# Transposing DMAs for the key and value tiles of an attention and FFN kernel

### Which function is being tuned?

```python
# x: (4, 4096, 2048) float32
def layernorm(x): return (x - mean(x)) / sqrt(var(x) + 1e-5)

def attn(x):                       # 16 query heads, 4 key/value heads, DH = 128
    q = rmsnorm((x @ Wq).reshape(b, s, 16, 128), q_gamma)
    k = rmsnorm((x @ Wk).reshape(b, s, 4, 128), k_gamma)
    v = (x @ Wv).reshape(b, s, 4, 128)
    scores = einsum('bqhd,bkhd->bhqk', q, repeat(k, 4)) * 128 ** -0.5   # causal
    out = einsum('bhqk,bkhd->bqhd', softmax(scores), repeat(v, 4))
    return out.reshape(b, s, 2048) @ Wo + x

def ffn(x):                        # weights rounded to fp8 (e4m3), 6144 wide
    fuse = silu((x @ gate_w) * gate_scale) * ((x @ up_w) * up_scale)
    return (fuse @ down_w) * down_scale

x = x + attn(layernorm(x))
x = x + ffn(layernorm(x))
```

### What was edited?

The normalised rows are transposed by DMAs of the sync queue from `xn` (three buffers in place of two) straight into `XT`; TensorE's transposes and the copies out of PSUM are gone, with their semaphores. In the first tile, keys and values are accumulated in four parts, each after its quarter of the weights. GpSimd asks for the identity and the mask after Wk and Wv, and for the first slices of Wq after the keys of the first tile. The two stores of a finished tile (`xnd`) come at other steps. In the FFN, the gate and up weights for the second half are asked for at four steps of the first down projection in place of two.

```diff
-    xn = [sb(f"xn{i}", D, BF16, (168 + 4 * i) * KB) for i in range(2)]
+    xn = [sb(f"xn{i}", D, BF16, at_kb * KB) for i, at_kb in enumerate((168, 172, 182))]
...
         def _(sp):
+            def load_x(n):
+                r = 4 * tile_of(n // 4) + n % 4
+                if n >= 3:
+                    sp.wait_ge(d_apply, n - 2)
+                sp.dma_start(out=xrow[n % 3][:, :], in_=x[r * 128:(r + 1) * 128, :]).then_inc(x_in[n % 3], 16)
+
+            def transpose(n):
+
+                u, i = divmod(n, 4)
+                sp.wait_ge(d_apply, n + 1)
+                if u >= 3:
+                    sp.wait_ge(t_v, 4 * (u - 2))
+                if u in (4, 6):
+                    sp.wait_ge(xs_out[0 if u == 4 else 1], 16)
+                dst = XT[u % 3][:, :].rearrange("p (dc t) -> p dc t", dc=DC)
+                sp.dma_start_transpose(out=dst[:, :, i * 128:(i + 1) * 128], in_=xn[n % 3][:, :]).then_inc(xt_in[i], 16)
+
+            for n in range(3):
+                load_x(n)
...
             for n in range(4 * NT):
...
+                if n + 3 < 4 * NT:
+                    load_x(n + 3)
+                transpose(n)
+                if n in (9, 17):
+
+                    u = n // 8 * 2 - 1
+                    for i in range(4):
+                        sp.wait_ge(xt_in[i], 16 * (u + 1))
+                    sp.dma_start(out=xnd[1 if n == 9 else 0], in_=XT[u % 3][:, :]).then_inc(xs_out[n // 17], 16)
...
         def _(pool):
-            pool.dma_start(out=ident[:, :], in_=idm).then_inc(cast_in, 16)
-            pool.dma_start(out=mask[:, :], in_=msk).then_inc(cast_in, 16)
...
+            pool.dma_start(out=ident[:, :], in_=idm).then_inc(cast_in, 16)
+            pool.dma_start(out=mask[:, :], in_=msk).then_inc(cast_in, 16)
+            pool.wait_ge(t_k, KVH)
             for g in range(2):
                 pool.dma_start(out=wq_slice(g)[:, :],
...
         def _(pe):
-            def transposes(n):
-                pe.wait_ge(d_apply, n + 1)
...
-                for dc in range(DC):
-                    dst = (tpA if dc < 8 else tpB)[:, (dc % 8) * 128:(dc % 8 + 1) * 128]
-                    mm = pe.transpose(dst, xn[n % 2][:, dc * 128:(dc + 1) * 128], ident[:, :])
-                mm.then_inc(t_tp, 1)
...
+            def tile_in(u):
+                for i in range(4):
+                    pe.wait_ge(xt_in[i], 16 * (u + 1))
...
+            for part in range(4):
+                pe.wait_ge(wk_in[part], 16)
+                for kvh in range(KVH):
+                    keys(0, kvh, range(4 * part, 4 * part + 4))
+            key_sums(0, 0)
+            key_sums(0, 1)
+            for part in range(4):
+                pe.wait_ge(wv_in[part], 16)
+                for j in range(4):
+                    values(0, j, range(4 * part, 4 * part + 4))
+                    if part == 0 and j < 2:
+                        key_sums(0, j + 2)
+            for u in range(1, NT):
                 keys(u, 0)
                 keys(u, 1)
                 key_sums(u, 0)
-                if ahead:
-                    transposes(4 * u + 4)
                 keys(u, 2)
...
             def apply(n):
                 r = 4 * tile_of(n // 4) + n % 4
                 dve.wait_ge(a_rstd, n + 1)
-                if n >= 2:
-                    dve.wait_ge(t_tp, n - 1)
-                dve.tensor_scalar(xn[n % 2][:, :], xrow[n % 3][:, :], mv[:, 2 * r:2 * r + 1], rstd[:, r:r + 1],
+                if n >= 3:
+
+                    dve.wait_ge(xt_in[(n - 3) % 4], 16 * ((n - 3) // 4 + 1))
+                dve.tensor_scalar(xn[n % 3][:, :], xrow[n % 3][:, :], mv[:, 2 * r:2 * r + 1], rstd[:, r:r + 1],
                                   ALU.subtract, ALU.mult).then_inc(d_apply, 1)
...
                 for n in range(3, 24):
                     down(hf, n)
-                    if hf == 0 and n in (12, 16):
-                        gate_up(1, (n - 12) // 4)
+
+                    if hf == 0 and n in (8, 14):
+                        gate(1, (n - 8) // 6)
+                    if hf == 0 and n in (11, 17):
+                        up(1, (n - 11) // 6)
```

More of the change, by code:

```diff
@@ L278, in _build @@
     xrow = [sb(f"xrow{i}", D, F32, (144 + 8 * i) * KB) for i in range(3)]
-    xn = [sb(f"xn{i}", D, BF16, (168 + 4 * i) * KB) for i in range(2)]
+    xn = [sb(f"xn{i}", D, BF16, at_kb * KB) for i, at_kb in enumerate((168, 172, 182))]
     ksq = [sb(f"ksq{i}", 512, BF16, (176 + i) * KB) for i in range(2)]
     krs = [sb(f"krs{i}", 512, F32, (178 + 2 * i) * KB) for i in range(2)]
[L282 to L285, removed]
+    gqB = sb("gqB", 128, F32, 0)
+    gkB = sb("gkB", 128, F32, 512)
     KVB = bank[2:6]
@@ L289, in _build @@
     x_in = [semaphore(f"x_in{i}") for i in range(3)]
+    xt_in = [semaphore(f"xt_in{i}") for i in range(4)]
     wk_in = [semaphore(f"wk_in{i}") for i in range(4)]
@@ L296, in _build @@
     d_apply = semaphore("d_apply")
-    d_evac = semaphore("d_evac")
     d_khat = semaphore("d_khat")
@@ L300, in _build @@
     a_rstd = semaphore("a_rstd")
-    a_evac = semaphore("a_evac")
     a_sq = semaphore("a_sq")
@@ L305, in _build @@
     a_v = semaphore("a_v")
-    t_tp = semaphore("t_tp")
     t_k = semaphore("t_k")
@@ L353, in _, with keys @@
         def _(pe):
-            def transposes(n):
-                pe.wait_ge(d_apply, n + 1)
[L356 to L360, removed]
-                for dc in range(DC):
-                    dst = (tpA if dc < 8 else tpB)[:, (dc % 8) * 128:(dc % 8 + 1) * 128]
-                    mm = pe.transpose(dst, xn[n % 2][:, dc * 128:(dc + 1) * 128], ident[:, :])
-                mm.then_inc(t_tp, 1)
[L366 to L369, removed]
+            def tile_in(u):
+                for i in range(4):
+                    pe.wait_ge(xt_in[i], 16 * (u + 1))
+            def keys(u, kvh, dcs=range(DC)):
+                if kvh == 0 and dcs[0] == 0:
+                    tile_in(u)
                 if u:
                     pe.wait_ge(a_v, 4 * (u - 1) + kvh + 1)
-                for dc in range(DC):
-                    if u == 0 and kvh == 0 and dc % 4 == 0:
-                        pe.wait_ge(wk_in[dc // 4], 16)
+                for dc in dcs:
                     mm = pe.matmul(KVB[kvh], wk_sb[:, dc * 512 + kvh * 128:dc * 512 + (kvh + 1) * 128],
                                    XT[u % 3][:, dc * 512:(dc + 1) * 512], start=dc == 0, stop=dc == DC - 1)
-                mm.then_inc(t_k, 1)
+                if dc == DC - 1:
+                    mm.then_inc(t_k, 1)
             def key_sums(u, kvh):
@@ L386, in key_sums, with values @@
                 pe.matmul(KSB[c % 2], ones[:, :], ksq[c % 2][:, :], start=True, stop=True).then_inc(t_ks, 1)
[L388 to L392, removed]
+            def values(u, j, dcs=range(DC)):
+                if dcs[0] == 0:
+                    pe.wait_ge(d_khat, KVH * u + j + 1)
+                for dc in dcs:
                     mm = pe.matmul(KVB[j], XT[u % 3][:, dc * 512 + j * 128:dc * 512 + (j + 1) * 128],
                                    wv_sb[:, dc * 512:(dc + 1) * 512], start=dc == 0, stop=dc == DC - 1)
[L395 to L400, removed]
+                if dc == DC - 1:
+                    mm.then_inc(t_v, 1)
+            for part in range(4):
[11 more added lines that the diff above has]
+            for u in range(1, NT):
                 keys(u, 0)
@@ L403, in _ @@
                 key_sums(u, 0)
-                if ahead:
-                    transposes(4 * u + 4)
                 keys(u, 2)
                 key_sums(u, 1)
-                if ahead:
-                    transposes(4 * u + 5)
                 keys(u, 3)
                 key_sums(u, 2)
-                if ahead:
-                    transposes(4 * u + 6)
                 values(u, 0)
                 key_sums(u, 3)
[L416 to L420, removed]
+                for j in range(1, 4):
+                    values(u, j)
         @blk.vector
@@ L466, in _ @@
                 stats(n + 1)
[L467 to L475, removed]
@@ L476, in _ @@
-                evacuate(n)
-            for u in range(NT):
[L478 to L501, removed]
+            dve.wait_ge(const_in, 96)
@@ new lines, in _ @@
+            dve.tensor_tensor(gg[:, :], gq[:, :], gk[:, :], ALU.mult)
+            dve.tensor_tensor(gqB[:, :], gqB[:, :], gkB[:, :], ALU.mult).then_inc(d_gam, 1)
+            dve.wait_ge(d_gam, 1)
+            dve.tensor_reduce(gmax[:, :], gqB[:, :], AX.X, ALU.max, apply_absolute_value=True).then_inc(d_gam, 1)
+            dve.wait_ge(d_gam, 2)
+            dve.tensor_scalar(biasC[:, :], gmax[:, :], -(128.0 ** 0.5), C_OFF, ALU.mult, ALU.add).then_inc(d_gam, 1)
+            dve.wait_ge(d_gam, 3)
@@ L502, in _ @@
+            for u in range(NT):
+                for i in range(4):
+                    n = 4 * u + 4 + i
+                    if n < 4 * NT:
+                        apply(n)
+                    if n + 1 < 4 * NT:
+                        stats(n + 1)
+                    khat_of(u, i)
```

(31 more changed lines are left out.)

### What does the profiler show before the change?

The page is one execution under the profiler, slowest core; times in us unless marked ns, Lnnn a source line. Parts: engine busy times, 40 slices in busy tenths (PEclk is TensorE's granted clock), DMA queues, the critical chain, the costliest instruction groups (busy, mean ns, idle before and its releaser), DMA issues.

```text
span 3386.3 us, 44182 instructions; the slowest of 8 cores (3359.6 to 3386.3 us)
## 1 busy us (share of the span) xinstructions
PE 3254.3 (96%) x15808; PEld 1501.4 (44%) x15808; DVE 1147.8 (34%) x1833; ACT 1005.5 (30%) x1195; POOL 353.3 (10%) x286
## 2 busy tenths in 40 slices
PE   5998999999999988999999999989999999999999
PEld 2444444444444433444444444434444444444444
DVE  5562777777777763111211110101211111110111
ACT  2442777788888872000001000000000100010000
POOL 1000012211111101111111000000000000000000
PEclk9999999999999998999999999999999999999999
DMA  9443756622222155567656664895566666654664
GB/s 221 141 154 73 151 146 174 176 88 88 102 86 75 63 103 87 73 57 100 95 49 53 75 44 57 95 100 82 73 39 39 38 38 38 44 38 43 100 96 76
DMA packets 334500, 293.66 MB, mean 87 GB/s; under 512 B 206288, under 2 KB 284496, under 8 KB 321360
## 3 DMA queue, kind: packets, MB, share of 16 engines
q0 software_dynamic: 284320, 146.98, 42.8%
q1 hardware_dynamic: 45360, 127.08, 11.6%
q10 hardware_dynamic: 4608, 16.78, 1.8%
HBM read 483.90 MB, written 54.53 MB: 159 GB/s over the span
## 4 chain that ended last, share of the span: by engine, by line
PE 82%; issue 2%; ACT 2%; DMA 2%; DVE 2%; DVEq 0%; ACTq 0%; POOLq 0%
PE psS L990 20%; PE psS L996 20%; PE psS L1022 9%; PE psS L918 6%; PE psAV L934 6%; PE psF L847 6%; PE psF L864 5%; PE psF L1022 5%; PE psAV L1022 5%; ACT pr L1218 1%; DMA dbuf<-dw 1%; DMA yrow<-x1d 1%; PE psF L878 0%; DVE pr L1073 0%; DVE av L1095 0%
## 5 line engine op out<-in xcount | busy, mean ns | idle before, releaser
L990 PE MATMUL psS<-yT,gbuf 128*128 128x512 bf16 x3072 | 696.5, 380 | 1.0 <-DVE yT L1127 1.0
L996 PE MATMUL psS<-yT,ubuf 128*128 128x512 bf16 x3072 | 694.4, 379 | 0.0
L1218 ACT ACTIVATE pr<-psS,biasC 128x1024 bf16<-128x1024 f32 (+3 forms) x640 | 622.9, 985 | 181.8 <-PE psS L918 161.1
L1281 ACT ACTIVATE gact<-psS,gs_sb 128x512 bf16<-128x512 f32 x192 | 131.9, 687 | 1589.1 <-PE psS L990 1589.1
L990 PEld LDWEIGHTS psS<-yT,gbuf 128*128 128x128 fp8e4 x3072 | 300.7, 98 | 363.2 <-issue 4.0
L996 PEld LDWEIGHTS psS<-yT,ubuf 128*128 128x128 fp8e4 x3072 | 300.6, 98 | 362.4
L1089 DVE TENSOR_TENSOR acc<-acc,pr 128x1024 bf16<-128x1024 bf16 (+3 forms) x544 | 331.0, 608 | 118.8 <-ACT pr L1218 69.1
L918 PE MATMUL psS<-qh,khat 128*128 128x512 bf16 (+3 forms) x1280 | 341.5, 348 | 17.1 <-ACT pr L1218 12.2
L1169 DVE SCALAR_TENSOR_TENSOR fuse_lo<-psS,us_sb,gact 128x512 bf16<-128x512 f32 x128 | 96.1, 751 | 770.8 <-PE psS L996 770.8
L934 PE MATMUL psAV<-pr,vtok 128*128 128x512 bf16 (+3 forms) x1280 | 342.0, 349 | 12.7 <-DVE pr L1073 7.7
L864 PE MATMUL psF<-wos,at 128*128 128x512 bf16 x1024 | 266.8, 379 | 0.0
(11 more groups left out here) (95 smaller groups left out, 2316.2 us busy)
## 6 DMA issues: line engine op xcount, KB each, us to landing
xrow<-x SPq DMA_DIRECT2D x32, 1024.0 KB, 7.4
wqs<-wqd POOLq DMA_DIRECT2D x24, 1024.0 KB, 5.2
wos<-wod POOLq DMA_DIRECT2D x24, 1024.0 KB, 8.0
gbuf<-gw POOLq DMA_DIRECT2D x48, 512.0 KB, 10.2
ubuf<-uw POOLq DMA_DIRECT2D x48, 512.0 KB, 16.7
dbuf<-dw POOLq DMA_DIRECT2D x48, 512.0 KB, 10.4
pc<-x SPq DMA_DIRECT2D x64, 256.0 KB, 3.6
x1d<-pc SPq DMA_DIRECT2D x64, 256.0 KB, 2.4
```

Source lines behind the costliest of these rows:

```text
L990: mm = pe.matmul(GB[n % 2], gbuf[w].bitcast(FP8)[:, dc * 256 + sub * 128:dc * 256 + (sub + 1) * 128], yT[2 * hf + tc2][:, dc * 512:(dc + 1 ...
L996: mm = pe.matmul(UB[n % 2], ubuf[w].bitcast(FP8)[:, dc * 256 + sub * 128:dc * 256 + (sub + 1) * 128], yT[2 * hf + tc2][:, dc * 512:(dc + 1 ...
L1218: act.activation(out=pair(pr[n % 4][:, :])[:, :, c0:512], in_=pair(psS[e % 2][:, :])[:, :, c0:512], func=AF.Exp, bias=biasC[:, 0:1], scale ...
L1281: act.activation(out=gact[n % 2][:, :], in_=GB[n % 2], func=AF.Silu, scale=gs_sb[:, icg:icg + 1]).then_inc(a_silu, 1)
```

### How fast was the old version?

| | |
|---|---|
| Time, median of 3 runs | 3391.53 us (3385.63 to 3406.34) |
| Profiled execution, its own time | 3387.84 us |
| Its span, slowest core | 3386.3 us (cores 3359.6 to 3386.3) |
| TensorE (PE) busy | 3254.3 us, 96% |
| VectorE (DVE) busy | 1147.8 us, 34% |
| ScalarE (ACT) busy | 1005.5 us, 30% |
| GpSimd (POOL) busy | 353.3 us, 10% |
| DMA moved | 293.66 MB, mean 87 GB/s |
| First query matmul after the first stage | at 326.72 us |

### What happened to the run time?

Run time went up by 0.59%.

The changed kernel is slower by 0.6%: the ratio to the kernel before is 1.0059, with a 95% interval of 1.0031 to 1.0087. The medians of all 16 runs of each (3431.53 and 3406.12 us) hold executions in which the clock of one die was lower; the ratio leaves them out. The profiled execution took 3417.73 us, with a span of 3415.9 us on the slowest core; before, the span was 3386.3 us.

A forecast was written before the change was run, and what follows sets the result against it. The prediction took TensorE to set the pace of the first stage, before the first query matmul; 3391 - 33 - 5 - 3 = 3350 us, given finally as 3352 us, with a range of 3325 to 3470.

The forecast's parts named there:

- 28 blocks of transposes leave TensorE's path: First stage, after the first tile: 28 blocks at 1.17 us each leave TensorE, 33 us less.
- the test of whether the DMAs fit: First stage, per block of rows: x load and transpose take 4.6 us of DMA, within TensorE's about 7 us.
- At the start 5 us less: Kernel start: waits become waits for transposing DMAs; keys by quarters and a later Wq give about 5 us.
- The wait for dw shrinks: First down stage: one wait of 11.8 us for down weights may shrink by half, counted as 3 us.
- The price of small pieces: Transposing DMAs, 2,048 pieces per block: 10.4 us at 82 ns per packet; taken to run nearer bulk speed.
- The way to the other side: First stage bound by DMA, 13.5 us a block against 8.6: 137 us more, 3529 us; slower by over 1% 0.31.

### Why was the prediction wrong, and what sets the time?

The forecast was 3350 us by its sum, 41 us less, with the transposing DMAs taken as free, and 3352 in its last line. The span grew by 29.6 us. **The main cause is that TensorE came to wait for rows from transposing DMAs, which are slow to issue and are started late.** With everything else of the change in place and the transposes left on TensorE, the kernel took 0.9997 of the time before (span 3385.5 us); with the DMAs it took 1.0059 (3415.9). Most of these 30.4 us arise at the start: with the four blocks of the first tile alone put back on TensorE, the span was 3388.9 us, in one execution. There the DMAs compete with the loads of weights. In the later tiles it is a matter of order, not of the DMAs' throughput: with key norms taken ahead of row statistics on ScalarE and rows normalised one block earlier on VectorE, DMAs and all, the kernel took 0.996 (0.9942 to 0.9977), though its start was as late.

- **28 blocks of transposes leave TensorE's path, 33 us less: the work went, the time did not.** Six tiles took 207.6 us before and 211.3 after. The step that failed was the test of whether the DMAs fit: it compared bytes and packets with 7 us per block, which is throughput, and left out the time until a block has landed and what the DMA must wait for. A transposing DMA held the sync queue for 5.3 us and landed 7.8 us after its issue, and VectorE normalised the second block of the next tile only behind the first normalised keys of this one, some 9 us into the tile. Three DMAs, one after another, followed, while the queue had stood idle for 8 us before. With rows normalised one block earlier and the norms first, six tiles took 173.1 us and TensorE was busy 40 of 40 us; norms first alone left them at 210.3.
- **The size of that term was near by luck.** The forecast took 1.17 us for a block, a mean that holds the slow blocks of the start (1.87 us busy for 16 transposes). In the six later tiles of the kernel before, a block delayed TensorE's next matmul by 0.89 us, 21.4 us for the 24; a wait of 2.0 to 2.3 us for normalised rows before one block of each tile, 12.4 us in all, was left out. Both together are 33.9 of the 34.5 us that the reordered kernel gains in these tiles. One tile's rows:

```profile
95.43 3.62 PE L375 MATMUL psAV<-xnT,wk_sb 128*128 128x512 bf16 x16
98.88 0.38 PE L386 MATMUL psF<-ksq,ones 128*128 128x512 bf16 x1
101.30 1.05 PE L363 MATMUL psS<-ident,xn 128*128 128x128 bf16 x16 [2.04 <-DVE xn L443]
102.19 3.62 PE L393 MATMUL psS<-wv_sb,xnT 128*128 128x512 bf16 x16
```

Whether rows normalised earlier would take these waits out of the kernel with TensorE's transposes as well was not tried. So the gain to 0.996 belongs to the DMAs and the new order together, and is not shown to be that of the DMAs.

- **At the start 5 us less: it was 39.3 us more, in two parts.** First, the four blocks of the first tile: the first two DMAs took 17.7 and 17.1 us of the queue, since the casting loads of Wk and Wv, asked for earlier, filled the DMA engines. With these loads held back, all four took 5.5 to 6.1 us and the keys started 12.4 us earlier; with the four blocks on TensorE, 27.4 us earlier. I had seen that the engines were saturated from 20 to 80 us, and drew from it that less should be asked of them, not that a new DMA on the critical path would be slow there. Second, 16.6 us within the first tile, which took 54.5 us in place of 38.0. Its matmuls need 28.5 us (132 at 3.45 us per 16), waits for normalised keys took 15.5 and the wait before the second tile 2.8; the other 7.7 us are for the most part matmuls at the lower clock. The quarters finish no head before all are finished, so the chain of key norms starts late. With the transposes on TensorE the first tile was 52.8 us long too, with no wait for a DMA in it, so the late Wq is not seen to lengthen it; a run with the quarters alone was not made. With whole heads in the changed kernel only 6.4 us came back, as transposing DMAs beside the late Wq loads took 10 us each and bound the second tile next.
- **The wait for dw shrinks, 3 us less: right in kind, too small on the slowest core.** The wait of 11.8 us went entirely and one of 3.2 us for up weights came; in all the part after the stage took 12.8 us less, and 13.6 in the kernel without transposing DMAs. On the four cores that had no such wait it took 1 to 5 us more.
- **The price of small pieces: between the two bounds.** The forecast had 1.6 us at bulk speed and 10.4 us at the software queue's 82 ns per packet for one block. It was 3.8 us of all engines, 30 ns per packet: 2.4 times the bulk price. By the Trainium skill ("DMA: Bandwidth & Descriptors", section "Why small descriptors are slow (HBM only)") transfers within SBUF are spared the penalty of small descriptors. That 30 ns lie below 82 agrees in direction and proves little, as the software queue's packets are larger, come from device memory and are cast; the factor of 2.4 is what the transposes paid here. The same page, in "Latency and other measured facts", gives transposing DMAs with a non-contiguous middle dimension 261 GB/s, by which a block would be an estimated 2.0 us; this kernel's 3.8 us decides.
- **The way to the other side** was named as a stage bound by DMA throughput, 137 us longer. The sign was that side's, the mechanism was not: at 3.8 us for a transpose and 3.1 for the x row, four blocks take 27.6 us of the engines, just under TensorE's 28.5 us a tile, and with the better order it ran so.

The sum on the slowest core, as measured: 22.7 us before the first keys, 16.6 in the first tile, 3.6 in the next six, -0.5 from there to the first query matmul, -12.8 after it: 29.6 us.

### What carries over to other kernels?

Work moved from a busy engine to DMA must be priced three ways: share of the DMA engines, time on the issuing queue, and time to landing, each where it happens. Here the start of the kernel, with weights loading, was the dearest place. When such a move frees the busy engine and the time stays, look for an idle stretch of the new queue and ask which instruction ahead in program order holds its input back; here normalising one block earlier, with the key norms moved ahead, turned a loss of 0.6% into a gain of 0.4%. Accumulating by quarters of the weights can start work sooner but finishes every piece late, so it can hurt where a long chain hangs on the first finished piece, as in this first tile of 52.8 us in place of 38.0. And when the metric is the slowest core, look at the others too: here a wait of 12 us on half of the cores went, and hid about as much of the loss.

### What did the runs show of the hardware?

- A transposing DMA of 0.5 MB holds its issuing queue for 5.3 us with free engines and up to 17.7 us beside casting loads; an ordinary DMA of 1 MB takes 0.3 to 0.5 us to issue. An ordinary load behind it on the queue waits as long: the x load behind the one of 17.7 us, begun at 14.44 us, was issued at 32.25.
- It moves 2,080 packets of about 250 bytes at about 30 ns each on 16 engines, 3.8 us in all, where the larger packets of the casting queue (517 bytes on average) take 82 ns.
- When a tile of 2 MB was stored beside it, a transposing DMA took about 10 us to issue (9.85 us at 215 us in the changed kernel).
- The granted clock fell after TensorE's waits at the start: 0.75 and 0.74 from 80 to 120 us in the changed kernel, where the kernel before had 1.00. From 90 to 107 us TensorE was busy 5.7 of 17 us, after waits of 5.7 and 4.8 us, at 0.50, the lower level (1.2 GHz); eight matmuls of 512 columns took 3.4 us at 107 us and 1.7 at 112 us. This makes the first tile longer.
